# A memset's semaphore in place of the gather's engine semaphore, in a two-layer graph network

### What is the reference?

```python
# x: (8, 2048, 256) f32, adj: (8, 2048, 2048) int32, S = 25
mask = A != 0
scores = jnp.where(mask, pri, neg_inf)              # pri = -column number
vals, idx = jax.lax.top_k(scores, S)                # the first 25 neighbours
feats = jax.vmap(lambda x, i: x[i])(X, idx)         # the gather
feats = jnp.where(valid[..., None], feats, neg_inf)
agg = feats.max(axis=2)
agg = jnp.where((degree <= S)[..., None], jnp.maximum(agg, 0.0), agg)
out = jax.nn.relu(jnp.einsum('bnf,fo->bno', jnp.concatenate([X, agg], axis=-1), W) + b)
# layer 0: x = layernorm(x + out)
# layer 1: x = layernorm(x + attention(x, adj)), 4 heads of 64, softmax over the neighbours
```

### Which lines change?

Each gather is issued without an engine semaphore. Behind each of them GpSimd sets a tile of 128 x 8 floats, which nothing reads, to zero, and this memset raises `s_pace` by one. The waits on `s_pace` stay as they were.

```diff
+        idle = sb("idle", [P, 8], F32)
...
                         nc.gpsimd.indirect_dma_start(
                             rows[:, c, r * C:(r + 1) * C], None, x_rows,
-                            bass.IndirectOffsetOnAxis(ap=idx[u][:, k:k + 1], axis=0),
-                            engine_sem=s_pace).then_inc(s_rows[c], 16)
+                            bass.IndirectOffsetOnAxis(ap=idx[u][:, k:k + 1], axis=0)).then_inc(s_rows[c], 16)
+                        nc.gpsimd.memset(idle[:], 0.0).then_inc(s_pace, 1)
```

### Where does the old version spend its time?

One profiled execution on the slowest core, in us unless ns is written; L12 is line 12 of the kernel. 1 busy time (PEld: TensorE's weight loads), 2 busy tenths in 40 slices (PEclk: granted clock), 3 DMA queues, 4 the chain that ended last, 5 costly groups with the idle time before them and its releaser, 6 DMA issues.

```text
span 4829.4 us, 57926 instructions
## 1 busy us (share of the span) xinstructions
PE 3456.2 (72%) x12546; PEld 1505.7 (31%) x12546; DVE 3972.6 (82%) x12445; ACT 2184.8 (45%) x4674; POOL 3426.7 (71%) x3204
## 2 busy tenths in 40 slices
PE   2333377777777777777877777777777777777897
PEld 1222233333333333333333333333333333332332
DVE  5555688888888888888988888888888888888687
ACT  4433444445454544544444454544444454443312
POOL 4777777777777777777777777777777777777300
PEclk9555588888888888888888888888888888888998
DMA  4444444444444444444444444444444444444200
GB/s 133 143 134 141 141 137 143 150 144 149 142 141 149 145 151 144 149 144 137 149 145 152 144 150 145 147 139 155 143 146 147 144 147 139 155 142 129 66 26 31
DMA packets 264400, 658.75 MB, mean 136 GB/s; under 512 B 62161, under 2 KB 128978, under 8 KB 247762
## 3 DMA queue, kind: packets, MB, share of 16 engines
q0 software_dynamic: 153600, 419.64, 29.5%
q1 hardware_dynamic: 110546, 236.66, 13.9%
HBM read 605.73 MB, written 50.33 MB: 136 GB/s over the span
## 4 chain that ended last, share of the span: by engine, by line
DMA 57%; issue 20%; POOL 13%; PE 5%; DVE 3%; POOLq 1%; ACT 0%; SPq 0%; DVEq 0%; ACTq 0%
DMA rows<-in_x_dram,idx 57%; POOL rows L513 13%; PE acc L1290 2%; PE pT L1290 2%; DVE uv L854 0%; DVE rmax L873 0%; DVE stf L975 0%; POOLq L505 0%; SPq L398 0%; POOLq L506 0%; DVE top L739 0%; DVE key_b L741 0%; PE acc L1213 0%; PE pT L1213 0%; DMA wcat<-in_L_gnn_W_dram 0%
## 5 line engine op out<-in xcount | busy, mean ns | idle before, releaser
L513 POOL DMA_INDIRECT rows<-in_x_dram,idx x3200 | 3426.5, 1071 | 1096.7 <-DMA rows<-in_x_dram,idx 956.9
L1290 PE MATMUL acc<-uv,hs 128*65 128x512 f32 x3840 | 1964.4, 657 | 148.5 <-DVE uv L854 148.3
L854 DVE SCALAR_TENSOR_TENSOR uv<-rq,qinv,maskT 128x512 f32<-128x512 f32 x1920 | 1412.4, 740 | 52.9 <-PE acc L1290 45.9
L1290 PEld LDWEIGHTS acc<-uv,hs 128*65 128x65 f32 x3840 | 538.7, 153 | 1286.2 <-issue 1038.9
L873 DVE TENSOR_TENSOR rmax<-rmax,rows 128x1280 f32<-128x1280 f32 x384 | 572.4, 1491 | 291.7 <-DMA rows<-in_x_dram,idx 290.3
L1268 PE MATMUL pA<-id,xh 128*128 128x128 f32 x256 | 78.5, 404 | 501.9 <-DVE xh L836 501.9
L562 ACT ACTIVATE stage<-pT 128x1024 bf16<-128x1024 f16 x256 | 263.1, 1028 | 357.4 <-PE pT L1179 267.7
L663 ACT ACTIVATE x1T<-pA 128x256 f32<-128x256 f32 x128 | 49.0, 383 | 822.5 <-PE pA L1268 822.5
L1258 PE MATMUL pB<-w_sb,xaT 128*128 128x256 f32 x1024 | 333.6, 483 | 115.3 <-DVE pad L756 72.1
L1245 PE MATMUL pA<-id,xt 128*128 128x128 f32 x256 | 66.1, 348 | 430.0 <-DVE agg L885 428.7
L1258 PEld LDWEIGHTS pB<-w_sb,xaT 128*128 128x128 f32 x1024 | 240.4, 242 | 204.0 <-issue 86.5
(11 more groups left out here) (129 smaller groups left out, 4475.3 us busy)
## 6 DMA issues: line engine op xcount, KB each, us to landing
adj_sb<-in_adj_dram SPq DMA_DIRECT2D x128, 1024.0 KB
rows<-in_x_dram,idx POOLq DMA_INDIRECT x3200
xh_dram<-xh SPq DMA_DIRECT2D x128, 256.0 KB, 2.3
xr<-xh_dram SPq DMA_DIRECT2D x64, 512.0 KB
xt<-in_x_dram SPq DMA_DIRECT2D x128, 128.0 KB
out_dram<-xr SPq DMA_DIRECT2D x32, 512.0 KB
w_sb<-in_L_gnn_W_dram SPq DMA_DIRECT2D x1, 512.0 KB
wcat<-in_L_gnn_W_dram SPq DMA_DIRECT2D x2, 128.0 KB
```

The costliest lines, as they stand in the source:

```text
L513: nc.gpsimd.indirect_dma_start(rows[:, c, r * C:(r + 1) * C], None, x_rows, bass.IndirectOffsetOnAxis(ap=idx[u][:, k:k + 1], axis=0), engi ...
L854: stt = nc.vector.scalar_tensor_tensor(uv[k][:, i, :], score_banks(quad, pair)[i][:], inv, m, ALU.max, ALU.mult)
L1290: last = nc.tensor.matmul(attend_banks(quad, pair)[i][0:HW, :], hs[:, (1 - quad.par) * JT + jt, h, :], uv[k][:, i, :], start=(jt == 0), st ...
```

### How long did it take before?

| | before |
|---|---|
| time, median of 3 runs | 4823.49 us (4820.08 to 4824.38) |
| the profiled execution | 4831.38 us, its span 4829.4 us |
| GpSimd (POOL) busy | 3426.7 us, 71% of the span |
| VectorE (DVE) busy | 3972.6 us, 82% |
| TensorE (PE) busy | 3456.2 us, 72% |
| ScalarE (ACT) busy | 2184.8 us, 45% |
| chain that ended last | DMA 57%, issue 20%, POOL 13%, PE 5%, DVE 3% |
| DMA packets | 264400, 658.75 MB |

### What did the forecast say?

The prediction took GpSimd's serial line of 3200 gathers to bound the kernel, each paying 0.12 us more for memset and gap: 4823 + 384 = 5207 us. It gave 5200 us as likeliest, range 4850 to 5430 us.

### What happened to the run time?

New time over old: 1.0548, so slower.

| | before | after |
|---|---|---|
| time, median | 4821.22 us (8 runs) | 5083.73 us (8 runs, 5080.01 to 5094.81) |
| ratio to before | | 1.0548, 95% interval 1.0536 to 1.056 |
| the profiled execution, its span | 4831.38, 4829.4 us | 5083.68, 5081.7 us |
| last gather starts at | 4522.7 us | 4772.3 us |
| from there to the end of the span | 306.7 us | 309.4 us |

The kernel is 262.5 us slower by the medians. One of the eight runs before was a slow one, 5131.07 us against 4816.80 to 4824.38 us for the others, and the ratio, 5.5%, leaves it out. In the two profiled executions the difference is 252.3 us, and 249.6 us of it have arisen when the last gather starts. So all but 2.7 us of the change lies in GpSimd's line of gathers.

What follows compares the result with a forecast made beforehand.

Steps and rivals of the forecast that it cites:

- GpSimd's line of gathers bounds the kernel, and a longer pitch comes out in full: GpSimd's 3200 serial gathers, 1.25 us apart, bound the kernel almost to its end; VectorE is next, some 12% behind.
- The memset takes about 0.11 us: New GpSimd memset behind each gather: about 0.11 us, as GpSimd's smaller memsets take 98 to 119 ns.
- The 0.30 us are the time from a release to a gather's start and stay: GpSimd's idle time before each gather: 0.30 us stays, so memset and gap add 3200 x 0.12 = 384 us.
- The gathers' own work stays as it is: Gathers on GpSimd: the change leaves each one's work as it is, 0.95 us busy in steady state.
- The strongest way to the other side: GpSimd's gap: mostly a late engine semaphore; pitch 1.12 us, kernel near 4450 us; chance of faster by over 0.2%: 0.25.
- The sum: Whole kernel: 4823 + 384 = 5207 us, likeliest 5200 us, range 4850 to 5430 us.
- the term of the memset: Each gather on GpSimd pays memset about 0.11 us and perhaps 0.01 us of gap: 3200 x 0.12 = 384 us.

### Why was the prediction right in its direction and too high?

The main cause of the loss of 262 us is the wait for the memset, not the memset. From the end of one gather to the start of the next, 0.30 us pass in any case. If the next gather must wait for a memset behind the last one, 0.12 us of memset and then 0.27 us until the gather starts stand there one after the other, 0.39 us, and each of 3200 gathers comes 0.09 us later. With the same memsets, but each gather waiting for the memset before the last, the kernel took 4830.85 us, 0.24% over the time before, where the changed kernel is 5.5% over it. An earlier wait by itself gives something back: with the engine semaphore, no memset and the same earlier wait the kernel took 4782.66 us. So the memsets, with the engine semaphore given up, cost 48 us when nothing waits for the latest of them, 15 ns for each gather, and waiting for it costs 253 us more.

Point by point:

- **GpSimd's line of gathers bounds the kernel, and a longer pitch comes out in full.** Right. The last gather starts 249.6 us later and the span ends 252.3 us later. VectorE did not become the bound: it was busy for 997.76 us of a stretch of 1200 us after the change, against 1048.78 us before.
- **The memset takes about 0.11 us.** Right: 118 ns at the median, 121 ns on average.
- **The 0.30 us are the time from a release to a gather's start and stay, so that the memset is paid on top, 0.12 us x 3200 = 384 us.** This is the step that failed. The 0.30 us are not the time from the wait's release to the start. With the engine semaphore kept, no memset, and each gather waiting one gather less far, the idle time before a gather was still 0.30 us and the kernel took 4782.66 us, 0.8% less. With a memset in the line and the engine semaphore as the release, the pitch was 1.25 us too. So a part of the memset lies in time that was lost anyway. What was really added is 0.12 + 0.27 - 0.30 = 0.09 us, 288 us for 3200 gathers. The range had a place for this, a wait that shortens by some of the memset's cost, but the sum put it at nothing.
- **The gathers' own work stays as it is.** Nearly right for an ordinary one (946 to 952 ns at the median), not for the sum. The mean fell from 1071 to 1059 ns, 36.8 us in all. It fell further with two memsets (1040 ns), as the line became slower. No run was made on why some gathers are long, so their meeting less of VectorE's work is a guess.
- **The strongest way to the other side: the 0.30 us belong to a late engine semaphore, the pitch falls to 1.12 us.** It didn't come. In a kernel with the engine semaphore, the memset and a wait for each ahead of every gather (6412.35 us), the wait on the engine semaphore stands in the trace as an instruction of its own, at 2003.4 us, with the gather ending at 2003.39 us. The engine semaphore comes at the gather's end.
- **The sum.** 5200 us was forecast and 5083.7 us measured, inside 4850 to 5430 us. The change of 262 us is 70% of the forecast 377 us, and the difference lies in the term of the memset (384 us forecast, 288 us by the rows), and for another 37 us in the gathers, which became shorter. Two later sizes that I took for a memset were too high as well. With two memsets behind each gather, the second was to add 0.12 us and added 0.05 us to the pitch, since the two overlap and take 0.16 us together. With a memset of 24 floats in place of 8 on each partition, the sixteen more were to add 45 ns and added 14 ns.

The paced line follows the end of a gather's issue and not the arrival of its data: in the kernel before the next gather starts 0.30 us after an end, while a gather's data land 2.8 us (median, in the kernel with two memsets) after the issue. The Trainium skill, page "Perfetto Trace Analysis", section "DMA Instruction — SWDGE (GPSIMD)", says that the profiler's end of such an instruction is when the last descriptor has been generated, not when the data have moved. The trace fits this: 0.95 us for the instruction against 2.8 us to the landing.

It stays open what a gather does in the 0.30 us between its end in the trace and the start of the next. Only that neither an earlier release nor a memset that isn't waited for changes it is shown. Open, too, are the 48 us between the two kernels with an earlier wait, one with the memset and one with the engine semaphore. The gathers of the first do 41 us more of work, 3460.2 against 3419.4 us. At the median they are 6 ns longer (952 against 946 ns), which would be 3200 x 0.006 = 19 us of it, but why they are longer wasn't tried.

### What carries over to other kernels?

A wait of an engine for its own last instruction costs what that instruction and its release take beyond the gap that the next instruction needs anyway. So find that gap first, by letting the wait lag one instruction behind, before you call idle time the price of the wait. A small instruction in a serial line may be nearly free, and waiting for it not. When such a line must be paced, use the signal of the slow instruction itself, or wait for the one before the last. Compare a kernel with a lagging wait with another that has the same lag, as the lag itself can gain something. And look in the trace whether a wait has become an instruction of its own: one for a signal that had come cost nothing here, one for the engine's own last instruction cost 0.47 to 0.78 us.

### What did the runs show of the hardware?

- With the engine semaphore kept, a memset behind each gather, and a second wait ahead of each gather for the memset before the last, the pitch went from 1.25 to 1.72 us and the kernel to 6412.35 us, 1591 us more than before. In the trace the wait for the gather just ended stands as an instruction of 17 ns, 3136 times, and 0.76 us pass from it to the next gather's start. With the wait for the memset moved to the start of each tile, and a memset of one element, the kernel took 4910.93 us; at 96 tile starts, where that wait is an instruction of its own, 1.08 us pass from one gather's end to the next start, and not 0.30 us. The number of waits is not the reason. In the kernel before, a separate wait for a free buffer stands ahead of every fifth gather, and except at the start of a quad the median gap there is the usual 0.30 us. What both dear cases share is a separate wait for something that GpSimd has only just ended; that this is the reason is argued, as no run exchanged the two waits. In the Trainium skill, page "Perfetto Trace Analysis", section "DMA Instruction — SWDGE (GPSIMD)", an instruction is pushed into a hardware wait queue and waits there for its semaphores, while the sequencer is already ready to decode the next one. That fits a gather with its own wait being ready at its release. The 0.76 us are not explained by it, and no run here shows the queue itself.
- Two memsets of 128x8, one behind the other on GpSimd, took 0.16 us together where one takes 0.12 us, and one of 128x24 took 132 ns where one of 128x8 takes 118 ns: 14 ns for 16 more elements, so for such small tiles the time is nearly all fixed.
- A gather carries two signals at once, its engine semaphore at the end of its issue (0.95 us) and its DMA's semaphore at the landing (2.7 us at the median in the kernel of 6412.35 us, whose gathers raise both).
